# Backward transforms of two frequencies in the two column halves, and the end of a spectral convolution fused with its inverse

## The chip, the cores and the metric

The kernel runs on the 8 NeuronCores of one Trainium2 chip. A core has five engines that run their own instruction streams and wait for each other on semaphores: TensorE (matmuls, with a weight load ahead of each), VectorE, ScalarE, GpSimd and SyncE. SyncE, ScalarE and GpSimd also issue DMA transfers, which all run on the same 16 DMA engines of the core. Four images are shared among the cores, two cores to an image; the two cores of an image do the same work but for which 64 of the 128 output channels the last layer computes. The metric is the device time of the slowest core, in microseconds (us); lower is better.

## The reference, cut to what matters

The network is a two-layer metaformer on `x[4, 128, 64, 64]`. The change touches only the last step of the last layer, the spectral unit (STU): a causal convolution over the 4096 tokens with 16 filters, done by transforms, with mixing matrices over the channels, plus an autoregressive part and the residual.

```python
def _stu_conv(phi, u, n):                      # n = 8192
    sgn = jnp.where(jnp.arange(sl) % 2 == 0, 1.0, -1.0)[None, :, None]
    Vf = jnp.fft.rfft(phi, n=n, axis=0)
    Uf_p = jnp.fft.rfft(u, n=n, axis=1)
    Uf_m = jnp.fft.rfft(u * sgn, n=n, axis=1)
    U_plus = jnp.fft.irfft(Vf[None, :, :, None] * Uf_p[:, :, None, :], n=n, axis=1)[:, :sl]
    U_minus = jnp.fft.irfft(Vf[None, :, :, None] * Uf_m[:, :, None, :], n=n, axis=1)[:, :sl]
    return U_plus, U_minus * sgn
def _compute_spectral(u, sigma, phi, Mpp, Mpm):
    U_plus, U_minus = _stu_conv(phi, u, PADDED_SL)
    s = sigma ** 0.25
    return (jnp.einsum('btkd,k,kde->bte', U_plus, s, Mpp)
            + jnp.einsum('btkd,k,kde->bte', U_minus, s, Mpm))
...
t = t + _L1_ffn_ref(_ln_t(t), ...)             # four lengths T, T/2, T/4, T/8, one chosen by its weight
```

## The kernel before, in words

The stages run one behind the other: a normalisation and a state-space scan (the first half of the time), a mixture of experts, four line-by-line convolution sweeps, and at the end the spectral unit: `spectral_stage` and `inverse_stage`, which the change touches. The transform of 4096 tokens is split in 32 frequencies `FREQS` (64 planes, real and imaginary) by 128 points.

`spectral_stage` works in 8 chunks of 4 frequencies; a chunk holds two *transforms* of two frequencies each (`STEP` = 2), so there are 16 transforms, numbered 0 to 15. For each chunk TensorE does, in one instruction stream that is written out by the loops of `tensor`:

- `forward` (L1831, L1833): the transform along 128 points, two per chunk, one chunk ahead;
- `make` (L1846), 32 product steps `m`: matrices times transformed input, each step 8 matmuls of 128 rows by 32 columns by 256, into one of four PSUM buffers (`product_bank`). ScalarE evicts the even steps (L1953) and VectorE the odd ones (L1923) into `product[g % 2]`, which is `first_products` or `products` in SBUF;
- `mix` (L1863), 64 groups of 4 matmuls: the products of the chunk before, two groups behind each product step. Eight groups fill a half of `y_bank`, which VectorE copies to `y` (`keep_y`, L1980), eight copies for a chunk. The 64 groups of the last chunk come behind its 32 steps, with nothing beside them;
- `backward` (L1876, L1878): the inverse transform of one transform's two frequencies, for each frequency two matmuls of 128 rows by 64 columns by 256 that accumulate in `back_bank[0:64, i]`. They stand behind steps 9 and 29 of a chunk; transforms 0 to 12 lie in the loop, 13 in the middle of the last mixing, 14 and 15 at the end. ScalarE evicts each (`keep_back`, L1945).

Between `mix` and `backward` the y of a transform goes through DRAM to be turned: SyncE's queue issues four small stores (`move_y`, L1769), waits for all, and issues four loads (`load_y`, L1778). SyncE does everything of one transform in order: the table `inv` (L1785), the y out and in, then `store` (L1791), which writes the backward result of the transform before to `yhat` in DRAM. For transform 15 ScalarE issues half of the y transfers.

A matmul of fp32 shows as two records (passes) in the trace, each with its weight load, so a backward is 8 passes.

At the end `yhat` is read as rows (plane by channel half, 128 rows of 32 channels by 128 points): 104 rows early (`load_rows`, L1799, `EARLY_PLANES` = 52 planes, the transforms 0 to 12) into space of `first_products`, and the other 24 by `inverse_stage` (L2027), behind the barrier between the two stages. Ahead of that barrier GpSimd loads `own` (L1910), the residual with the autoregressive part, in four transfers, which it starts when the y of transform 15 has come in. `inverse_stage` then does 8 matmuls of 128 rows by 64 columns by 512 (L2044), alternating the two halves of the partitions, VectorE adds (L2054), and SyncE and ScalarE store the output (L2022).

What sets the order: no scheduler; each engine's stream is written by hand, with `FORWARD_AT = (5, 13)` and `BACKWARD_AT = {9: 1, 29: 2}` as the steps behind which the transforms stand.

## Time and profile before

| | |
|---|---|
| time, median of 3 runs | 2174.68 us (2173.73 to 2227.45) |
| the profiled execution | 2172.63 us, span of its slowest core (core 0) 2170.8 us |
| spans of the 8 cores | 2156.4 to 2170.8 us |
| TensorE busy | 1844.4 us, 85% |
| VectorE busy | 1470.0 us, 68% |
| ScalarE busy | 1042.8 us, 48% |
| GpSimd busy | 802.6 us, 37% |
| HBM | read 96.00 MB, written 20.97 MB, mean 54 GB/s |

All times of the trace are microseconds from the span's start on core 0. The spectral unit's loop over the chunks runs from about 1750 to 2098, the last mixing and the last transforms to about 2142, the inverse from 2154 to the end. "Idle before" in brackets is how long the engine stood still ahead of an instruction and what it waited for; "issue" there is a wait for nothing that the profile shows. PEclk is the granted share of TensorE's full clock.

### The profile page before, as it was taken

The page shows a single profiled execution, that of the slowest core. Times are in us where ns is not written, and L with a number is a line of the kernel's source. Part 1 is how long each engine was busy: PE and PEld are TensorE (multiplying, and loading weights), DVE is VectorE, ACT ScalarE, POOL GpSimd, SP SyncE. Part 2 cuts the span into 40 slices and gives each one's busy share as a digit, 9 for nine tenths or more (in the row PEclk, how much of TensorE's full clock was granted, in tenths as well). Part 3 has the DMA queues.
Part 4 walks back from the last instruction along what each step waited for, and adds up shares of the span by engine and source line. Part 5 has one row for each costly group of instructions (what it writes and reads, how often), then busy time and mean ns, then how long its engine had stood idle before and what let it go on. Part 6 is the DMA issues. An engine that isn't in the chain of part 4 may idle for free. (4 is left out here: it accounts for less than half of the span.)

```text
span 2170.8 us, 63067 instructions; the slowest of 8 cores (2156.4 to 2170.8 us)
## 1 busy us (share of the span) xinstructions
PE 1844.4 (85%) x27598; PEld 1196.5 (55%) x27598; DVE 1470.0 (68%) x2850; ACT 1042.8 (48%) x1615; POOL 802.6 (37%) x655
## 2 busy tenths in 40 slices
PE   6688888888888888778986999989999889999982
PEld 2344444444444444324466888878888456665651
DVE  3699999999999999947846444455556344454440
ACT  4689999999999999621131000060000343443430
POOL 0388888888888888810024000000122000000000
PEclk8799999999999999988987999999999999999996
DMA  2322222222222222130031020020000432222123
GB/s 71 88 69 69 69 69 69 69 69 71 77 69 69 72 73 73 29 111 1 1 104 41 3 66 4 4 47 3 3 4 3 112 106 66 68 58 60 42 61 86
DMA packets 86751, 121.03 MB, mean 56 GB/s; under 512 B 26026, under 2 KB 50858, under 8 KB 85291
## 3 DMA queue, kind: packets, MB, share of 16 engines
q1 hardware_dynamic: 68419, 87.50, 15.6%
q10 hardware_dynamic: 17736, 28.45, 4.6%
q8 instruction: 216, 3.54, 0.7%
q0 software_dynamic: 320, 1.05, 0.2%
q14 instruction: 60, 0.49, 0.1%
HBM read 96.00 MB, written 20.97 MB: 54 GB/s over the span
## 5 line engine op out<-in xcount | busy, mean ns | idle before, releaser
L883 POOL TENSOR_TENSOR mamba_h<-mamba_h,mamba_c_rep 128x512 f32<-128x512 f32 x512 | 635.9, 1277 | 126.3 <-DVE mamba_carry L768 125.7
L779 DVE TENSOR_TENSOR_SCAN mamba_h<-mamba_decay,mamba_carry,mamba_inject 128x512 f32<-128x512 f32 x512 | 628.9, 1270 | 36.0 <-ACT mamba_decay L672 30.7
L1369 PE MATMUL sweep_bank<-sweep_state,sweep_taps 128*128 128x64 bf16 x13500 | 459.1, 194 | 57.5 <-DVE sweep_state L1467 25.5
L1369 PEld LDWEIGHTS sweep_bank<-sweep_state,sweep_taps 128*128 128x128 bf16 x13500 | 427.8, 98 | 89.4 <-DVE sweep_state L1467 69.1
L484 PEld LDWEIGHTS mamba_inject<-sb_ident,mamba_prod 128*128 128x128 f32 x2048 | 247.1, 147 | 351.3 <-DVE mamba_h L779 231.4
L484 PE MATMUL mamba_inject<-sb_ident,mamba_prod 128*128 128x128 f32 x2048 | 329.2, 290 | 100.8 <-DVE mamba_h L779 90.4
L672 ACT ACTIVATE mamba_decay<-mamba_dt_rep,sb_a_log 128x512 f32<-128x512 f32 x512 | 350.7, 710 | 50.6 <-DMA mamba_dt_rep<-dt_kept 27.2
L1846 PE MATMUL spectral_product_bank<-spectral_x,sb_matrices 128*32 128x256 f32 x4096 | 264.7, 381 | 0.8 <-DVE spectral_x L1970 0.8
L662 ACT ACTIVATE mamba_prod<-mamba_dtu_t,mamba_b_t 128x256 f32<-128x256 f32 x512 | 234.7, 495 | 5.5 <-PE mamba_inject L484 5.1
L1467 DVE SCALAR_TENSOR_TENSOR sweep_state<-sweep_bank,wide 128x64 bf16<-128x64 f32 x250 | 60.1, 241 | 241.2 <-PE sweep_bank L1369 241.2
L1910 POOL DMA_DIRECT2D first_products<-own_kept x4 | 2.8, 696 | 463.7 <-DMA spectral_y_t<-y_within 454.2
L499 PE MATMUL mamba_y_bank<-mamba_h,sb_sum_sel 128*32 128x512 f32 x1024 | 152.2, 670 | 6.7 <-POOL mamba_h L883 6.7
L757 DVE TENSOR_TENSOR mamba_prod<-mamba_dtu_t,mamba_held 128x1024 f32<-128x1024 f32 x128 | 153.4, 1199 | 5.0 <-ACT mamba_dtu_t L650 5.0
L1539 POOL TENSOR_TENSOR sweep_taps_rest<-sb_sweep,sweep_taps 128x1152 f32<-128x1152 f32 x4 | 9.5, 2374 | 380.4 <-ACT sweep_taps L1496 380.4
L1846 PEld LDWEIGHTS spectral_product_bank<-spectral_x,sb_matrices 128*32 128x32 f32 x4096 | 116.1, 110 | 61.5 <-issue 11.3
L435 PE MATMUL mamba_front<-mamba_x_in,sb_conv_w 128*128 128x512 f32 x256 | 135.0, 618 | 1.1 <-DVE sb_a_log L818 1.1
L1923 DVE COPY products<-spectral_product_bank 128x512 f32<-128x512 f32 x64 | 68.6, 1072 | 87.5 <-PE spectral_product_bank L1846 87.5
L1923 DVE COPY first_products<-spectral_product_bank 128x512 f32<-128x512 f32 x64 | 69.1, 1080 | 85.0 <-PE spectral_product_bank L1846 84.8
L1953 ACT ACTIVATE first_products<-spectral_product_bank 128x512 f32<-128x512 f32 x64 | 70.9, 1108 | 108.3 <-PE spectral_product_bank L1846 108.3
L1953 ACT ACTIVATE products<-spectral_product_bank 128x512 f32<-128x512 f32 x64 | 70.4, 1099 | 102.3 <-PE spectral_product_bank L1846 102.3
L1574 POOL TENSOR_TENSOR x_sb<-x_sb,wide 128x64 f32<-128x64 f32 x64 | 30.7, 481 | 234.9 <-DVEq L1460 132.4
L204 ACT ACTIVATE norm_t_unused<-norm_t_bias 128x1 f32<-128x1 f32 x2 | 0.4, 203 | 243.8 <-DVE norm_t_bias L245 243.8
(258 smaller groups left out, 2287.9 us busy)
## 6 DMA issues: line engine op xcount, KB each, us to landing
mamba_dt_rep<-dt_kept SPq DMA_DIRECT2D x128, 256.0 KB, 4.3
mamba_c_rep<-c_kept ACTq DMA_DIRECT2D x64, 256.0 KB, 3.7
dt_kept<-mamba_dt SPq DMA_DIRECT2D x16, 512.0 KB, 2.8
sweep_table<-in_forward SPq DMA_DIRECT2D x2, 3072.0 KB, 14.7
fwd<-in_forward ACTq DMA_DIRECT2D x16, 384.0 KB, 4.4
spectral_inv<-in_backward SPq DMA_DIRECT2D x16, 384.0 KB, 3.5
sweep_raw<-in_m_all SPq DMA_DIRECT2D x4, 1024.0 KB, 12.4
uhat<-products SPq DMA_DIRECT2D x3, 1024.0 KB, 7.0
```

The source lines that it names most:

```text
L435: mm = nc.tensor.matmul(front[:, half], conv_in[:, j, half * C:(half + 1) * C], x_in[:, q % 2, q // 2, j:j + NT], start=(j == 0), stop=(j ...
L484: mm = nc.tensor.transpose(inject[:, (GROUPS * U + n) % 3, C * t:C * (t + 1)], prod[:, j % 2, t, k].rearrange("p n c -> p (n c)"), consts[ ...
L499: mm = nc.tensor.matmul(y_bank[32 * k:32 * (k + 1), half], w["sum_sel"][:], h[:, state_at(U, PARTS * b + k)], start=False, stop=(j == QUAD ...
L662: nc.scalar.activation(prod[:, j % 2, t, :, part], dtu_by_32[:, t], ACT.Identity, scale=b_t[:, q % 2, t, n:n + 1]).then_inc(prod_act, 1)
L672: nc.scalar.activation(decay[:, (GROUPS * U + n) % DECAYS], dt_rep[:, k], ACT.Exp, scale=neg_a[:, n:n + 1]).then_inc(decayed, 1)
L757: nc.vector.tensor_tensor(prod[:, j % 2, t].rearrange("p k n c -> p n k c"), dtu_t[:, t].unsqueeze(1).to_broadcast(lanes).rearrange("p n ( ...
L779: nc.vector.tensor_tensor_scan(h[:, state_at(U, n)], decay[:, (GROUPS * U + n) % DECAYS], inject[:, (GROUPS * U + n) % 3], carry[:, v, n:n ...
L883: nc.gpsimd.tensor_tensor(h[:, at], h[:, at], c_rep[:, U % 2, j], ALU.mult).then_inc(weighed, 1)
L1369: mm = nc.tensor.matmul(out, taps[:, k % 2, q, j], state[:, slot, part, j:j + SIDE], start=False, stop=(part == 2 and j == KERNEL - 1))
L1846: mm = nc.tensor.matmul(product_bank[QS * tile:QS * (tile + 1), n % BANKS, e], matrices[:, EACH * m + e], x[:, g % 2, tile], start=True, s ...
L1923: copy(product[g % 2][:, :, EACH * m:EACH * (m + 1)].rearrange("q f e -> q e f"), product_bank[:, n % BANKS]).then_inc(kept, 1)
L1953: keep(act, lambda out, src: nc.scalar.activation(out, src, ACT.Copy), g, m, kept_act)
```

## The change

*Column halves.* `backward` writes the two frequencies of a transform to the two halves of the partitions (`back_bank[OUT * i:OUT * (i + 1)]`), which are the two column halves of TensorE's array, and takes them in turns: part 0 of both, then part 1 of both. `back` and its eviction become 128 partitions by 256 and not 64 by 512; `store` becomes two transfers, one for each frequency.

*The last chunk.* While chunk 7's products are made, the mixing of chunk 6 goes at eight groups to three steps (`LAST_PACE`), so that it is through behind step 23, and the copies of its y stand behind the steps that `LAST_KEEPS_AT` names.

*Loads.* Early rows are now 96 (transforms 0 to 11), issued by SyncE behind the y loads of transform 13. `own` is loaded by ScalarE behind its keep of step 26, and no longer by GpSimd. ScalarE issues half of the y transfers of transform 14 as well as of 15.

*Fused inverse.* `inverse_stage` is gone: its work stands in `spectral_stage`, without a barrier, with PSUM space of `product_bank`. The inverse is split by rows: `invert_early` takes the 96 early rows, behind the last mixing and ahead of backward 14; `invert_late` adds the 32 others behind backward 15. These come in four loads (`load_late`), one for each of the transforms 12 to 15, when its store has landed.

The diff, cut to its core:

```diff
-EARLY_PLANES = PLANES - 3 * PAIR_PLANES
+EARLY_PLANES = PLANES - 4 * PAIR_PLANES
...
+    LAST_PACE = 3
+    LAST_KEEPS_AT = {3: 0, 7: 1, 9: 2, 13: 3, 15: 4, 19: 5, 21: 6, 25: 7}
+    OWN_LOAD_AT = 26
+    EARLY = TRANSFORMS - 4
+    EARLY_ROWS = 2 * EARLY_PLANES
...
-        back = s.sb("back", [OUT, 2, STEP, 2, C])
+        back = s.sb("back", [STEP * OUT, 2, 2, C])
+        out_bank = product_bank[:].rearrange("p b e q -> p b (e q)")
-        back_bank = s.ps("back_bank", [C, STEP, 2, C])
+        back_bank = s.ps("back_bank", [STEP * OUT, 2, C])
...
             def store(g):
                 sp.wait_ge(back_kept, g + 1)
+                for i in range(STEP):
+                    first = 2 * (STEP * g + i)
+                    sp.dma_start(yhat_dram[first:first + 2].rearrange("r e n -> e r n"),
+                                 back[OUT * i:OUT * (i + 1), g % 2]).then_inc(stored[g % 2], 16)
...
+            def load_late(g):
+                sp.wait_ge(stored[g % 2], 16 * STEP * (g // 2 + 1))
+                planes = slice(2 * STEP * g, 2 * STEP * (g + 1))
+                sp.dma_start(rows[4 * STEP * g:4 * STEP * (g + 1)],
+                             yhat_dram[planes].rearrange("p (x e) n -> (p x) e n", x=2)).then_inc(late_loaded, 16)
...
             for g in range(TRANSFORMS):
                 load_inv(g)
-                if g == TRANSFORMS - 2:
-                    load_rows()
-                if g == TRANSFORMS - 1:
+                if g >= TRANSFORMS - 2:
                     move_y(sp, sp.dma_start, g, range(TILES // 2))
                     load_y(sp, sp.dma_start, g, range(STEP // 2))
                 else:
                     move_y(sp, sp.dma_start, g)
                     load_y(sp, sp.dma_start, g)
+                if g == TRANSFORMS - 3:
+                    load_rows()
                 if g:
                     store(g - 1)
+            load_late(EARLY)
+            load_late(EARLY + 1)
             store(TRANSFORMS - 1)
-            for k in range(2):
-                sp.wait_ge(stored[k], 16 * TRANSFORMS // 2)
+            load_late(EARLY + 2)
+            load_late(EARLY + 3)
+            store_out(sp, sp.dma_start, 0)
...
-                for i in range(STEP):
-                    nc.tensor.matmul(back_bank[0:OUT, i], y_t[:, k, i, 0], inv[:, k, i, 1:3], start=True, stop=False,
-                                     skip_group_check=True)
-                    mm = nc.tensor.matmul(back_bank[0:OUT, i], y_t[:, k, i, 1], inv[:, k, i, 0:2], start=False,
-                                          stop=True, skip_group_check=True)
+                for part in range(2):
+                    for i in range(STEP):
+                        mm = nc.tensor.matmul(back_bank[OUT * i:OUT * (i + 1)], y_t[:, k, i, part],
+                                              inv[:, k, i, 1 - part:3 - part], start=(part == 0), stop=(part == 1),
+                                              skip_group_check=True)
...
+            def invert_late():
+                pe.wait_ge(late_loaded, 16 * (TRANSFORMS - EARLY))
+                for c in range(OUT_CHUNKS):
+                    for side in range(2):
+                        first = CH * (OUT_CHUNKS * side + c)
+                        mm = nc.tensor.matmul(out_bank[64 * side:64 * (side + 1), c], inverse[EARLY_ROWS:],
+                                              rows[EARLY_ROWS:, first:first + CH], start=False, stop=True,
+                                              skip_group_check=True)
+                    mm.then_inc(transformed, 1)
...
+                    if g == CHUNKS - 1:
+                        for c in range(min(GROUPS, TOGETHER * m // LAST_PACE),
+                                       min(GROUPS, TOGETHER * (m + 1) // LAST_PACE)):
                             mix(g - 1, c)
...
+            invert_early()
             backward(TRANSFORMS - 2)
             backward(TRANSFORMS - 1)
+            invert_late()
```

What it does to the order is seen at three places. TensorE, from the last product steps (`spectral_product_bank<-spectral_x`) to the last backward that lies between mixing; before:

```order
L1846 MATMUL spectral_product_bank<-spectral_x,sb_matrices 32x256 x8
L1863 MATMUL spectral_y_bank<-first_products,mixer 4x64 x8
L1846 MATMUL spectral_product_bank<-spectral_x,sb_matrices 32x256 x8
L1863 MATMUL spectral_y_bank<-first_products,mixer 4x64 x8
L1863 MATMUL spectral_y_bank<-products,mixer 4x64 x128
L1876 MATMUL spectral_back_bank<-spectral_inv,spectral_y_t 64x256
L1878 MATMUL spectral_back_bank<-spectral_inv,spectral_y_t 64x256
L1876 MATMUL spectral_back_bank<-spectral_inv,spectral_y_t 64x256
L1878 MATMUL spectral_back_bank<-spectral_inv,spectral_y_t 64x256
L1863 MATMUL spectral_y_bank<-products,mixer 4x64 x128
```

The same place on TensorE now (L1880 is `make`, L1897 `mix`, L1911 `backward`, L1922 and L1931 the two parts of the inverse, which write `product_bank`), to the end of its work:

```order
L1897 MATMUL spectral_y_bank<-first_products,mixer 4x64 x12
L1880 MATMUL spectral_product_bank<-spectral_x,sb_matrices 32x256 x48
L1911 MATMUL spectral_back_bank<-spectral_inv,spectral_y_t 64x256 x4
L1880 MATMUL spectral_product_bank<-spectral_x,sb_matrices 32x256 x16
L1897 MATMUL spectral_y_bank<-products,mixer 4x64 x128
L1911 MATMUL spectral_back_bank<-spectral_inv,spectral_y_t 64x256 x4
L1897 MATMUL spectral_y_bank<-products,mixer 4x64 x128
L1922 MATMUL spectral_product_bank<-first_products,sb_inverse 64x512 x8
L1911 MATMUL spectral_back_bank<-spectral_inv,spectral_y_t 64x256 x8
L1931 MATMUL spectral_product_bank<-first_products,sb_inverse 64x512 x8
```

Before, the last two product steps still carried two groups of chunk 6's mixing (8 matmuls from `first_products`); now the last eight steps carry none. The inverse stands in the same stream, half of it ahead of backward 14.

SyncE's queue, from the store of transform 12 (`yhat<-spectral_back`) on; before:

```order
L1791 DMA yhat<-spectral_back 64x4x128
L1785 DMA spectral_inv<-in_backward 128x2x384
L1799 DMA first_products<-yhat 104x4096
L1769 DMA y_within<-spectral_y 4x32x64 x4
L1778 DMA spectral_y_t<-y_within 64x2x64 x4
L1791 DMA yhat<-spectral_back 64x4x128
L1785 DMA spectral_inv<-in_backward 128x2x384
L1769 DMA y_within<-spectral_y 4x32x64 x2
L1778 DMA spectral_y_t<-y_within 64x2x64 x2
L1791 DMA yhat<-spectral_back 64x4x128 x2
```

SyncE now, from the y loads of transform 13 to the store of transform 15; behind it stand two more late loads and the output's stores:

```order
L1801 DMA spectral_y_t<-y_within 64x2x64 x4
L1823 DMA first_products<-yhat 96x4096
L1815 DMA yhat<-spectral_back 64x2x128 x2
L1808 DMA spectral_inv<-in_backward 128x2x384
L1792 DMA y_within<-spectral_y 4x32x64 x2
L1801 DMA spectral_y_t<-y_within 64x2x64 x2
L1815 DMA yhat<-spectral_back 64x2x128 x2
L1808 DMA spectral_inv<-in_backward 128x2x384
L1792 DMA y_within<-spectral_y 4x32x64 x2
L1801 DMA spectral_y_t<-y_within 64x2x64 x2
L1815 DMA yhat<-spectral_back 64x2x128 x2
L1829 DMA first_products<-yhat 8x4096 x2
```

The early rows (104x4096, now 96x4096) moved ahead of the store of transform 12 and the table of 14, directly behind the y loads of 13; the y transfers of 14 are two and two, and the late loads (8x4096) stand between the last stores.

ScalarE, from the keeps of chunk 7's steps 12 to 30 (`products<-spectral_product_bank`) on; before:

```order
L1945 ACTIVATE spectral_back<-spectral_back_bank 64x512
L1953 ACTIVATE products<-spectral_product_bank 128x2x256 x10
L1945 ACTIVATE spectral_back<-spectral_back_bank 64x512 x2
L1769 DMA y_within<-spectral_y 4x32x64 x2
L1778 DMA spectral_y_t<-y_within 64x2x64 x2
L1945 ACTIVATE spectral_back<-spectral_back_bank 64x512 x2
```

ScalarE now (L2010 is the keep, L1993 the eviction of a backward):

```order
L1993 ACTIVATE spectral_back<-spectral_back_bank 128x256
L2010 ACTIVATE products<-spectral_product_bank 128x2x256 x8
L2001 DMA first_products<-own_kept 32x16x128 x4
L2010 ACTIVATE products<-spectral_product_bank 128x2x256 x2
L1993 ACTIVATE spectral_back<-spectral_back_bank 128x256
L1792 DMA y_within<-spectral_y 4x32x64 x2
L1993 ACTIVATE spectral_back<-spectral_back_bank 128x256
L1801 DMA spectral_y_t<-y_within 64x2x64 x2
L1792 DMA y_within<-spectral_y 4x32x64 x2
L1801 DMA spectral_y_t<-y_within 64x2x64 x2
L1993 ACTIVATE spectral_back<-spectral_back_bank 128x256 x2
L1784 DMA out<-first_products 32x8x128 x4
```

The four loads of `own` stand ahead of the keeps of steps 28 and 30, and the y of transform 14 is moved between the evictions of 12 and 13.

## Rows read from the trace of the kernel before

**Rows 1.** Busy time of each engine by stretch: loop, and behind the last product.

```profile
core 0: us, PE busy (x) PEld busy (x) DVE busy (x) ACT busy (x) POOL busy (x), PEclk, DMA share, GB/s
2000.00:2050.00 50.00, 48.67 (x1224) 31.67 (x1220) 25.59 (x31) 21.34 (x21) 0.00 (x0) 1.00 0.15 37
2095.00:2124.00 29.00, 12.92 (x513) 9.37 (x516) 5.68 (x8) 2.11 (x3) 0.00 (x0) 0.82 0.40 93
```

**Rows 2.** Timeline, TensorE: start, us, engine line op names count [idle before].

```profile
2069.41 0.62 PE L1876 MATMUL spectral_back_bank<-spectral_inv,spectral_y_t 128*64 128x256 f32 x2 [1.72 <-issue]
...
2071.25 1.07 PE L1846 MATMUL spectral_product_bank<-spectral_x,sb_matrices 128*32 128x256 f32 x16
...
2093.18 0.62 PE L1876 MATMUL spectral_back_bank<-spectral_inv,spectral_y_t 128*64 128x256 f32 x2
...
2095.02 1.07 PE L1846 MATMUL spectral_product_bank<-spectral_x,sb_matrices 128*32 128x256 f32 x16
```

**Rows 3.** Groups of instructions: count, busy, mean ns of one, idle before.

```profile
L1923 DVE COPY products<-spectral_product_bank 128x512 f32<-128x512 f32 x64 | 68.6, 1072 | 87.5 <-PE spectral_product_bank L1846 87.5
...
L1615 PE MATMUL tokens_bank<-wide,sb_m_u 128*64 128x512 f32 (+2 forms) x48 | 11.1, 593 | 1.9 <-PEq L84 1.9
...
L2044 PE MATMUL inverse_bank<-first_products,sb_inverse 128*64 128x512 f32 x16 | 6.5, 992 | 17.6 <-DMA first_products<-yhat 17.6
```

**Rows 4.** Timeline, product steps with no mixing (chunk 0).

```profile
1752.29 5.39 PE L1846 MATMUL spectral_product_bank<-spectral_x,sb_matrices 128*32 128x256 f32 x96 [0.78 <-DVE spectral_x L1970]
```

**Rows 5.** Timeline, the y of transform 13.

```profile
2098.11 0.66 DVE L1980 COPY spectral_y<-spectral_y_bank 128x512 f32<-128x512 f32 x1
...
2098.80 3.64 SPq L1769 DMA_DIRECT2D y_within<-spectral_y  x4
...
2106.18 2.45 SPq L1778 DMA_DIRECT2D spectral_y_t<-y_within  x4
...
2110.19 1.08 PE L1876 MATMUL spectral_back_bank<-spectral_inv,spectral_y_t 128*64 128x256 f32 x2 [6.60 <-issue]
```

**Rows 6.** Timeline, early rows, the y of 14 and 15.

```profile
2111.19 0.32 SPq L1799 DMA_DIRECT2D first_products<-yhat  x1
2111.55 5.97 SPq L1769 DMA_DIRECT2D y_within<-spectral_y  x4
...
2123.84 3.41 SPq L1778 DMA_DIRECT2D spectral_y_t<-y_within  x4
...
2123.86 2.32 PE L1863 MATMUL spectral_y_bank<-products,mixer 128*4 128x64 f32 x80 [7.33 <-issue]
...
2129.07 2.17 SPq L1769 DMA_DIRECT2D y_within<-spectral_y  x2
...
2135.32 1.17 SPq L1778 DMA_DIRECT2D spectral_y_t<-y_within  x2
...
2138.35 1.08 PE L1876 MATMUL spectral_back_bank<-spectral_inv,spectral_y_t 128*64 128x256 f32 x2 [4.38 <-DMA spectral_y_t<-y_within]
```

**Rows 7.** Busy time by stretch, inside the load of early rows.

```profile
2112.00:2120.00 8.00, 4.53 (x181) 3.08 (x179) 1.38 (x2) 0.59 (x1) 0.00 (x0) 0.88 0.82 192
```

**Rows 8.** Timeline, the end.

```profile
2141.68 0.59 ACT L1945 ACTIVATE spectral_back<-spectral_back_bank 64x512 f32<-64x512 f32 x1 [4.21 <-PE spectral_back_bank L1878]
...
2150.52 0.66 POOL L1910 DMA_DIRECT2D first_products<-own_kept  x1 [3.02 <-issue]
...
2154.40 0.31 SPq L2027 DMA_DIRECT2D first_products<-yhat  x1
...
2159.20 6.54 PE L2044 MATMUL inverse_bank<-first_products,sb_inverse 128*64 128x512 f32 x16 [17.57 <-DMA first_products<-yhat]
```

**Rows 9.** DMA issues: ns min/median/max and count; then size and landing.

```profile
L1597 SPq DMA_DIRECT2D rows<-u_kept x4: 331/567/2621, 1709.6 to 1711.2; - x4
...
L1791 SPq DMA_DIRECT2D yhat<-spectral_back x16: 600/602/611, 1838.6 to 2142.3; - x16
...
yhat<-spectral_back SPq DMA_DIRECT2D x16, 128.0 KB, 2.5
```

More of the change, by code:

```diff
@@ L1701, in spectral_stage @@
 def spectral_stage(nc, tag, w, matrices, mixer, product, by_plane, fwd, fwd_loaded, uhat_dram, uhat_stored, y_dram,
-                   yhat_dram, own_dram, rows, rows_loaded, own, own_loaded):
+                   yhat_dram, own_dram, rows, rows_loaded, own, own_loaded, inverse, inverse_loaded, mask_col, out_dram,
+                   out_stored):
     HALF = 64
@@ L1732, in spectral_stage @@
     LOAD_AT = (8, 16)
+    LAST_PACE = 3
[3 more added lines that the diff above has]
+    EARLY_ROWS = 2 * EARLY_PLANES
+    OUT_CHUNKS = OUT * LEN // (2 * 64 * NT)
+    CH = NT // 128
     DIRECT = TRANSFORMS // SPANS
@@ L1761, in spectral_stage, with store_out @@
         zeroed = s.sem("zeroed")
+        late_loaded = s.sem("late_loaded")
+        transformed = s.sem("transformed")
+        added = s.sem("added")
         block = ctx.enter_context(nc.Block())
+        def store_out(eng, dma_start, xx):
+            for c in range(0, OUT_CHUNKS, 2):
+                eng.wait_ge(added, c + 2)
+                for side in range(2):
+                    first = X_EACH * xx + CH * (OUT_CHUNKS * side + c)
+                    at = 64 * side + BLOCKS * xx
+                    dma_start(out_dram[first:first + 2 * CH].rearrange("c (j t) -> j c t", j=BLOCKS),
+                              own[at:at + BLOCKS, CH * c:CH * (c + 2)]).then_inc(out_stored, 16)
         def move_y(eng, dma_start, g, tiles=range(TILES)):
@@ L1943, in keep_back, with load_own @@
                 if g >= 2:
-                    act.wait_ge(stored[g % 2], 16 * (g // 2))
-                nc.scalar.activation(back[:, g % 2], back_bank[0:OUT], ACT.Copy).then_inc(back_kept, 1)
+                    act.wait_ge(stored[g % 2], 16 * STEP * (g // 2))
+                nc.scalar.activation(back[:, g % 2], back_bank[:], ACT.Copy).then_inc(back_kept, 1)
+            def load_own():
+                act.wait_ge(mixed, KEEPS * (CHUNKS - 1))
+                for side in range(2):
+                    for xx in range(2):
+                        first = X_EACH * xx + X_EACH // 2 * side
+                        at = 64 * side + BLOCKS * xx
+                        nc.scalar.dma_start(own[at:at + BLOCKS], own_dram[first:first + X_EACH // 2].rearrange(
+                            "c (j t) -> j c t", j=BLOCKS)).then_inc(own_loaded, 16)
             for g in range(2, 2 * PARTS_OF_CHUNK):
@@ L1960, in _ @@
             keep_back(TRANSFORMS - 1)
+            store_out(act, nc.scalar.dma_start, 1)
         @block.vector
@@ L2052, in _ @@
+            dve.wait_ge(own_loaded, 64)
+            for c in range(OUT_CHUNKS):
                 dve.wait_ge(transformed, c + 1)
-                tile = x[:, CH * c:CH * (c + 1)]
-                nc.vector.scalar_tensor_tensor(out=tile, in0=bank[:, c].rearrange("p (c t) -> p c t", c=CH),
-                                               scalar=w["mask_col"][:, 0:1], in1=tile, op0=ALU.mult,
+                tile = own[:, CH * c:CH * (c + 1)]
+                nc.vector.scalar_tensor_tensor(out=tile, in0=out_bank[:, c].rearrange("p (c t) -> p c t", c=CH),
+                                               scalar=mask_col[:, 0:1], in1=tile, op0=ALU.mult,
@@ L2165, in metaformer @@
         spectral_stage(nc, "spectral", a, small["matrices"], mixer, (first_products, products), by_plane, fwd, fwd_loaded,
-                       uhat_dram, uhat_stored, y_dram, yhat_dram, own_dram, rows, planes_loaded, own, own_loaded)
-        inverse_stage(nc, "inverse", small, inverse_loaded, rows, planes_loaded, own, own_loaded, yhat_dram, out, out_stored)
+                       uhat_dram, uhat_stored, y_dram, yhat_dram, own_dram, rows, planes_loaded, own, own_loaded,
+                       small["inverse"], inverse_loaded, small["mask_col"], out, out_stored)
 def kernel(**inputs):
```

83 lines of the change are left out of this document (23 added, 60 removed).

## The prediction, made before the changed kernel was run

> **What bounds the kernel now.** I read the table of stretches first. In the loop over the chunks TensorE is busy 48.67 of 50 us at a granted clock of 1.00, so there a TensorE microsecond is a microsecond of the span; in the 29 us behind the last product it is busy 12.92 and the clock has sunk to 0.82 [rows 1]. So two stretches have to be read, each with its own limit.
>
> The loop, from the timeline: one backward transform keeps TensorE from 2093.18 to 2095.02, 1.84 us, in the middle of product work [rows 2]. The end is a chain of transfers. The last y of chunk 6 is copied at 2098.11 to 2098.77, moved out at 2098.80, loaded back from 2106.18, and the backward transform of it starts at 2110.19 [rows 5]. Then the load of early rows (104 rows of 16 KB) is issued at 2111.19, the y of the next transform is queued behind it on SP, and both that y (load at 2123.84) and TensorE's mixing (idle 7.33 us until 2123.86) go on 12.65 us later [rows 6]. The last backward starts at 2138.35, its eviction is at 2141.68, yet the late load goes out only at 2154.40: GpSimd still issues the last load of `own` at 2150.52 and the stage's closing barrier waits for it. The inverse starts at 2159.20; from there to the end of the span are 11.6 us [rows 6, 8].
>
> **The sum.** It is made against the profiled execution, 2172.63 us with a span of 2170.8; the median of the runs shown is 2174.68, 2.05 us more. I carry the old trace's times along and subtract at the end what the loop saved before chunk 7.
>
> *Column halves in the loop.* The four matmuls of a backward are eight passes of 256 columns; 1.84 us is eight passes of 0.213 with 0.13 of draining. Now the two frequencies write opposite partition halves, alternately. That this overlaps is seen in two places: the 48 passes of 512 columns of L1615, whose matmuls alternate halves, would be 48 x 0.427 = 20.5 us in line and take 11.1; the inverse's 16, at the lower clock 13.7 in line, take 6.5 [rows 3]. Four steps of 0.213 and 0.13 of draining are 0.98 us, so each transform saves 0.86. Thirteen lie in the loop: eleven ahead of chunk 7's second half save 9.5 us (transforms 0 to 10), two within chunk 7 save 1.7. The waits for y ahead of a backward, such as 1.72 us at 2069.41 [rows 2], are counted from a copy behind the transform before, so they neither shrink nor grow. Bounds: no overlap saves 0; at most 1.84 each goes.
>
> *Chunk 7.* A product step alone takes 0.865 us (5.39 us for 96 passes, six steps, the last 0.2 of it draining) [rows 4]. From 2071.25 to 2093.18 twenty steps with forty mixing groups took 21.93 us [rows 2], so a group costs (21.93 - 17.3)/40 = 0.116. By the new pace steps 0 to 9 carry 26 groups and not 20, 0.7 us more, which the 1.72 us wait covers: backward 11 still starts at 2069.41 and ends at 2070.39. Steps 10 to 23 with 38 groups: 14 x 0.865 + 38 x 0.116 = 16.5, so step 24 starts at 2086.9 and step 25 ends at 2088.6. VectorE then keeps it (1.1 [rows 3]) and copies the last y of chunk 6 (0.66 [rows 5]): 2090.4, where it was 2098.77. Steps 24 to 31 carry no mixing, so no work is lost.
>
> *`own` on ScalarE.* Its four loads stand behind the keep of step 26. Queued behind them are the keeps of steps 28 and 30, which only the final mixing waits for: the four product buffers let steps 27 to 31 go on. One issue costs between 0.33 and 2.62 us (the loads of rows, the nearest in shape) [rows 9], four between 1.3 and 10.5; I take 2.3, the median. Up to about 3 us nothing shows, as VectorE's keep of step 31 ends later. The megabyte flies beside the y moves of transform 13; below nothing is not possible, above it is 5 us (what the y moves of 14 lost beside the early rows: 12.3 us from issue to load, against 7.4 for those of 13 [rows 5, 6]). Other queue, small rows: I take 1.0.
>
> *To the early rows.* From the y copy's end to the end of the y load's issue are 2108.63 - 2098.77 = 9.86 us [rows 5]. So the load of 96 early rows, now behind it on SP, goes out at 2090.4 + 9.86 + 1.0 = 2101.3.
>
> *Through the early rows.* Until the y of 14 could be loaded it took 12.65 us. In that flood 0.82 of the sixteen engines were busy and moved 192 GB/s [rows 7]: 13 engines, and 104 rows are eight on each of 13. The 1664 KB take 8.7 us at that rate. 96 rows are six on each of sixteen, 6.5 us, 2.2 less; if only bytes count it is 0.7 less. I take 2.2. Now the store of transform 12 and the table of 14 (512 KB) stand between these rows and the y moves: 2.6 us at the same rate. 12.65 - 2.2 + 2.6 = 13.0: y moved at 2114.3.
>
> The Trainium skill (DMA: Bandwidth & Descriptors, on why a DMA increments its semaphore by 16) says that a transfer is split over the largest number up to 16 that divides the outermost sizes, which is 13 for 104 rows and 16 for 96. The row's 0.82 agrees. By this rule the sum is the one made here, by bytes alone it is 1.5 us longer.
>
> *To the last backward.* From y moved to the next y move it took 2129.07 - 2123.84 = 5.23, of which 3.41 issued four loads [rows 6]. Now SP issues two (1.17), since ScalarE issues the others, and the store is two transfers and not one (0.6 more [rows 9]): 1.17 + 1.82 + 0.6. From there to the load 6.25, to the backward 3.03 [rows 6], as before. In all 12.9: backward 15 starts at 2127.2, where it was 2138.35.
>
> TensorE's second half of mixing and the early part of the inverse lie under this. It mixes from about 2104, stops for the flood as before (at most to 2114), and the last y copy is then ready at 2117, just before SP comes to move it (2117.9). The early inverse, 6.5 us, and backward 14 end near 2125, 2 us before they would hurt.
>
> *From the last backward to the end.* Its eviction began 3.33 us after it [rows 6, 8]: eight passes of about 0.42, double the loop's 0.213, the lower clock level (1.2 GHz). Four steps are 1.7. The copy, half as long per partition: 0.4. Two store issues, the last landing 2.5 after its issue [rows 9]: 3.2. The last late load: old 4.8 us from issue to TensorE for 24 rows [rows 8]; eight rows need one 16 KB packet per engine and not two, 1.1 less by the flood's 8.7/8: 3.7, between 2.5 (the stores) and 4.8. No barrier and no GpSimd. Then 11.6 as before, since 32 rows of contraction stream the same 512 columns: the early half earns nothing here. In all 20.6, where it was 32.45. The end comes at 2147.8.
>
> Less 9.5: a span of 2138.3, 32.5 less. That is 2140.1 us for this execution, 2142.2 against the median; 11.2 from the halves in the loop, 21.3 from the end.
>
> **The rivals.**
> *The flood leaves the path.* If the y of 14 gets through beside the early rows as that of 13 did (7.4 us), it saves 5 to 6, and the end comes near 2136. For: half of it now goes by ScalarE's queue. Against: y shared its engines with the flood in the old trace and waited.
>
> *The halves don't overlap.* Then 11.2 in the loop and 1.7 at the end come back: 2155. Against are both cases in [rows 3].
>
> *Chunk 7 collides.* TensorE idled 7.33 us in the mixing, where no semaphore stands, while the flood ran [rows 6]. The loads of `own` now run under chunk 7's last steps. If they hold it as long, or if y 13 loses the full 5, the end comes at 2146 to 2150.
>
> *Slower than before: switching halves drains TensorE.* Each backward switches halves at each of its four matmuls. The gains in the end remain (21.3), so thirteen backwards have to grow by 1.64 us each, 0.41 a switch, before the time is worse; at 0.6 a switch (2.4 each) it is 31 us, and the time 2184. For it: going in and out of a backward already costs 0.13 of draining. Against: L1615 switches 23 times, and its 11.1 us are 0.9 above the 10.2 of 24 steps, 0.04 a switch [rows 3].
>
> By the Trainium skill (TensorEngine Tiling (Array Packing), Key Properties) a change of tiling mode drains the engine, a change of tile within a mode does not; both halves are one mode. The trace agrees in L1615. Were every switch such a drain, the time would be that of this rival.
>
> **How the numbers follow.** The forecast as summed (2137 to 2147) has 0.62. The flood off the path 0.13, with half of that reaching below 2135; no overlap 0.10; the collision 0.11; drains 0.04. The likeliest gives 2142 us. The range takes the forecast, the flood off the path and the collision, and stops short of most of the no-overlap case: 2131 to 2155. A gain of over 2% (about what a measurement of this kernel can tell from no change) needs 2131.2, which only a hidden flood together with a late load at its lower bound reaches: 0.11. Slower by over 2% needs 2218, beyond even drains at 0.6: 0.02. Within 2%: 0.87.
>
> **What would show it.** Right: a backward of 0.98 us in the loop; the last y copy of chunk 6 some 8 us ahead of where it stood to chunk 7's start; early rows issued once, 10 us sooner; no GpSimd in the end; some 20 us from the last backward's start to the end. Wrong: a backward above 1.3 us; TensorE idle in steps 26 to 31; a y of 14 that is moved in under 9 us behind the early rows, or in over 16; the early inverse ending behind the last y load, which puts TensorE's 6.5 us on the path.

## The result and the profile after

The changed kernel takes 2151.32 us, median of 20 runs (2145.24 to 2253.55); the kernel before took 2175.57 on the same chip. The ratio is 0.9893, 95% interval 0.9879 to 0.9908: 1.1% faster, by about 24 us where 32.5 were forecast. By the bound of 2% it is no change that counts as faster. The profiled execution took 2154.04 us, its slowest core (core 4) 2152.0.

Whatever the kernel, in some executions some cores pass 100 us and more of the loop at a granted clock of 0.81 and need about 350 us and more for it; so below the stages are compared by their lengths on each core, and the table gives means over all eight.

| stage (us, mean of 8 cores) | before | forecast | after | after, second chip |
|---|---|---|---|---|
| start of the span to the first product step | 1746.8 | unchanged | 1749.8 | 1749.7 |
| first to last product step | 344.0 | 11.2 less | 334.3 | 335.9 |
| last product step to the end | 73.1 | 21.3 less | 57.0 | 56.6 |
| move of the y of 13 to the issue of the early rows | 12.3 | 10.9 | 11.6 | 11.7 |
| early rows to the y of 14 moved | | 13.0 | 12.3 | 12.0 |
| y of 14 moved to the last backward | | 12.9 | 14.2 | 14.0 |
| last backward to the end | 32.2 | 20.6 | 23.2 | 23.1 |

The first line is not touched by the change; it lies between 1746.8 and 1754.9 in the profiles of all the kernels here. Now the same views as before, of core 4. First busy time by stretch, which answers to [rows 1], with the late inverse as a third stretch:

```profile
core 4: us, PE busy (x) PEld busy (x) DVE busy (x) ACT busy (x) POOL busy (x), PEclk, DMA share, GB/s
1990.00:2040.00 50.00, 48.72 (x1280) 31.95 (x1276) 26.64 (x32) 21.91 (x22) 0.00 (x0) 1.00 0.19 49
2093.00:2115.00 22.00, 12.50 (x520) 10.66 (x520) 5.81 (x8) 1.84 (x4) 0.00 (x0) 0.81 0.59 144
2139.00:2147.00 8.00, 7.09 (x16) 1.69 (x16) 2.37 (x4) 0.00 (x0) 0.00 (x0) 0.50 0.19 43
```

The loop is TensorE's as before; in the stretch behind it the DMA engines are half as busy again (0.59 where it was 0.40); the late inverse runs wholly at a clock of 0.50, the lower level (1.2 GHz).

The timeline of a backward transform in the loop ([rows 2]):

```profile
2049.62 1.08 PE L1911 MATMUL spectral_back_bank<-spectral_inv,spectral_y_t 128*64 128x256 f32 x8 [0.84 <-issue]
2050.63 1.07 PE L1880 MATMUL spectral_product_bank<-spectral_x,sb_matrices 128*32 128x256 f32 x16
```

From its start to the next product step are 1.01 us, where it was 1.84. The timeline behind the loop ([rows 5, 6]), first of SyncE and ScalarE's queue, then of TensorE:

```profile
2087.29 4.80 ACTq L2001 DMA_DIRECT2D first_products<-own_kept  x4
...
2088.10 3.32 SPq L1792 DMA_DIRECT2D y_within<-spectral_y  x4
2097.81 3.52 SPq L1801 DMA_DIRECT2D spectral_y_t<-y_within  x4
2101.44 1.03 SPq L1823 DMA_DIRECT2D first_products<-yhat  x1
...
2106.36 1.90 SPq L1792 DMA_DIRECT2D y_within<-spectral_y  x2
2114.90 1.20 SPq L1801 DMA_DIRECT2D spectral_y_t<-y_within  x2
...
2118.61 2.73 SPq L1792 DMA_DIRECT2D y_within<-spectral_y  x2
2125.34 1.46 SPq L1801 DMA_DIRECT2D spectral_y_t<-y_within  x2
...
2094.30 2.85 PE L1897 MATMUL spectral_y_bank<-products,mixer 128*4 128x64 f32 x184 [1.61 <-ACT products L2010]
...
2113.01 2.11 PE L1897 MATMUL spectral_y_bank<-products,mixer 128*4 128x64 f32 x80 [2.65 <-issue]
```

The early rows go out once, on this core 13.3 us behind the move of the y of 13 (11.6 on the mean). ScalarE's four issues of `own` took 4.80 us, and TensorE waited 1.61 us for the keep behind them. The last backward and the end are read from the chain of waits (start, us, what), which answers to [rows 8]:

```profile
2128.93 1.99 PE spectral_back_bank L1911 x8
...
2130.94 0.39 ACT spectral_back L1993
...
2131.35 0.58 SPq L1815
...
2131.98 3.98 DMA yhat<-spectral_back
...
2135.97 3.73 DMA first_products<-yhat
...
2139.75 7.12 PE spectral_product_bank L1931 x16
```

GpSimd and the barrier are gone from the end. The store of 15 landed 3.98 us behind its second issue, where 2.5 had been taken.

### The profile page after: what moved, and what is told of

It reads as the page before. It is cut to its first block and busy times, and to the rows that moved or that the text cites. A ratio compares the mean times of both kernels' runs of the same rounds, so it can differ in the third digit from the quotient of the medians.

```text
span 2152.0 us, 63105 instructions; the slowest of 8 cores (2130.4 to 2152.0 us)
## 1 busy us (share of the span) xinstructions
PE 1833.7 (85%) x27614; PEld 1191.2 (55%) x27614; DVE 1469.2 (68%) x2850; ACT 1039.3 (48%) x1615; POOL 800.5 (37%) x651
## 5 line engine op out<-in xcount | busy, mean ns | idle before, releaser
L779 DVE TENSOR_TENSOR_SCAN mamba_h<-mamba_decay,mamba_carry,mamba_inject 128x512 f32<-128x512 f32 x512 | 628.4, 1266 | 38.5 <-ACT mamba_decay L672 31.7
L1880 PE MATMUL spectral_product_bank<-spectral_x,sb_matrices 128*32 128x256 f32 x4096 | 264.0, 382 | 0.8 <-DVE spectral_x L2032 0.8
L1880 PEld LDWEIGHTS spectral_product_bank<-spectral_x,sb_matrices 128*32 128x32 f32 x4096 | 116.9, 111 | 62.4 <-issue 11.5
L2010 ACT ACTIVATE first_products<-spectral_product_bank 128x512 f32<-128x512 f32 x64 | 70.9, 1107 | 106.5 <-PE spectral_product_bank L1880 106.5
L2010 ACT ACTIVATE products<-spectral_product_bank 128x512 f32<-128x512 f32 x64 | 70.3, 1102 | 100.8 <-PE spectral_product_bank L1880 100.8
```

The costliest lines, as they stand in the source:

```text
L779: nc.vector.tensor_tensor_scan(h[:, state_at(U, n)], decay[:, (GROUPS * U + n) % DECAYS], inject[:, (GROUPS * U + n) % 3], carry[:, v, n:n ...
L1880: mm = nc.tensor.matmul(product_bank[QS * tile:QS * (tile + 1), n % BANKS, e], matrices[:, EACH * m + e], x[:, g % 2, tile], start=True, s ...
L2010: keep(act, lambda out, src: nc.scalar.activation(out, src, ACT.Copy), g, m, kept_act)
```

## The experiments

All are compared with the stages of the table; "the end" is the stretch behind the last product step, 57.0 and 56.6 us in the two profiles of the changed kernel. The ratios are against the kernel before on the same chip. Those of the kernels built on the changed one have intervals that all overlap with its own (0.9879 to 0.9908), so which of them is the fastest is not told by the times, and what an edit does is read from the stages. The new pace of chunk 7 and the y transfers of 14 in two queues weren't run each alone.

**The halves alone, and all but the halves.**

```diff
 e1, on the kernel before: only
+mm = matmul(back_bank[OUT * i:OUT * (i + 1)], y_t[:, k, i, part], inv[:, k, i, 1 - part:3 - part], ...)
+sp.dma_start(yhat_dram[first:first + 2]..., back[OUT * i:OUT * (i + 1), g % 2])   # two stores
 e2, on the changed kernel: the old backward and its one store
```

> The kernel before with nothing but the column halves (backward, its bank, its eviction, the store in two). The theory, that a backward in the loop costs TensorE 1.04 us where it cost 1.84: the loop from the first to the last product step is 10 us shorter than before (344.0 us, mean of the cores, to 334), the last backward's eviction comes 1.3 us sooner behind its start, and the whole is 11 to 13 us less than before. The rival, that waits for y ahead of the backwards take the gain back: the loop is shorter by under 5 us.

> The changed kernel with the backward, its bank, its eviction and its store as they were before; the last chunk, the loads and the fused inverse stay changed. If halves and end add up, it stands 10 to 13 us above the changed kernel (about 2163) and the stretch from the last product step to the end is within 2 us of the changed kernel's 57.0. If the shorter backward also lets the end's transfers start better, it stands 15 us above.

e1: ratio 0.9943 (0.9921 to 0.9965), 12 us less; the loop takes 336.0 us instead of 344.0, the end 74.1 instead of 73.1. So by the stages it is 7 us less: 8 of the theory's 10 in the loop, and not the rival's under 5; the last eviction comes 1.5 us sooner behind its backward. e2: ratio 0.9904 (0.9880 to 0.9927); its loop is back at 345.2, but its end takes only 54.6. One line of the trace by source line (count, ns min/median/max, first and last start), core 3 of the kernel before, the changed one and e2, shows the loop:

```profile
L1846 PE MATMUL spectral_product_bank<-spectral_x,sb_matrices x4096: 379/379/636, 1740.6 to 2086.0; 128*32 128x256 f32 x196
```

```profile
L1880 PE MATMUL spectral_product_bank<-spectral_x,sb_matrices x4096: 379/379/636, 1755.0 to 2086.7; 128*32 128x256 f32 x196
```

```profile
L1879 PE MATMUL spectral_product_bank<-spectral_x,sb_matrices x4096: 379/379/632, 1750.0 to 2094.9; 128*32 128x256 f32 x196
```

345.4, 331.7 and 344.9 us. So the halves are worth 8 to 11 us in the loop, and 1 to 2.4 of that come back behind it. The times agree less well: without the halves 11 us more were expected, and the two ratios lie 0.1% apart with 0.3% of uncertainty. The gain in the loop is shown by the stages, not by the time.

**The changed kernel again, on another chip.**

> The changed kernel as it is, beside the others of this call on one chip. Theory: the loop takes 334 us from the first product step to the last and the end behind it 57 us as in its own trace, 0.989 of the kernel before. Rival: the two halves cost throttling somewhere on a busier chip (one core of another run had a loop of 356 us at a granted clock of 0.81), and the ratio is then above 0.992.

Ratio 0.9853 (0.9792 to 0.9914); loop 335.9, end 56.6. The theory holds.

**GpSimd's wait in the kernel before.**

```diff
-            pool.wait_ge(y_loaded[1], 16 * 2 * STEP * (TRANSFORMS // 2))
```

> The kernel before, but GpSimd's four loads of own wait only for the mixing of chunk 6 and not for the y of transform 15, so they are done some 25 us ahead of the barrier. The theory, that the barrier between the stages waited for GpSimd: the late load goes out 3 to 4 us behind the last store's landing, 8 us less in all. The rival, that the loads now beside the y of 13 delay it as much: 3 us less or nothing.

By the time nothing can be told (0.9991, 0.9957 to 1.0025); by the stages the end is 66.6 us instead of 73.1, nearer to the theory. The timeline of core 0 answers to [rows 8]:

```profile
2109.41 0.65 POOL L1909 DMA_DIRECT2D first_products<-own_kept  x1 [3.45 <-issue]
```

```profile
2144.75 0.31 SPq L2026 DMA_DIRECT2D first_products<-yhat  x1
```

Counted from the first product step the last `own` is issued 34 us sooner on this core, and the late load waits for it no more: from the last backward to the late load are 7.1 us instead of 16.1 (means of 8 cores). The last store has landed 6.6 us behind the last backward, so the barrier itself costs no more than 0.5. But the last backward comes 2.3 us later, 1.1 of it ahead of the early rows and 1.5 behind them, where the loads now lie beside the y of 13 and 14. Of the 16 us by which the changed kernel's end is shorter, 6.6 are had by this one line.

**Where `own` and the early rows lie.**

```diff
 e12: load_own() off ScalarE, and
+        def _(pool):
+            pool.wait_ge(y_loaded[0], 16 * 2 * STEP * (TRANSFORMS // 2))   # y of 14
+            ... the four loads of own
 e5: load_rows() off SyncE, load_own() off ScalarE, and
+        def _(pool):
+            pool.wait_ge(mixed, KEEPS * (CHUNKS - 1)); pool.wait_ge(stored[k], 16 * STEP * (EARLY // 2))
+            ... the early rows, then the four loads of own
```

> The changed kernel with the four own loads on GpSimd, once the y of 14 is loaded, instead of on ScalarE in the last part of the loop. Theory, by the prediction's price of 1.0 us for these loads ahead of the y of 13: from the move of the y of 13 to the issue of the early rows 10.6 us instead of 11.6, and the end no more than 1 us shorter. Rival: they cost far more there, through the y of 13 (moved to loaded 9.7 us, where 7.4 was the time without them), through 1.6 us in which TensorE waited for a ScalarE that was issuing, and through 2 to 5 us in which TensorE waits for nothing that the profile names while the DMA engines are busy; the last backward transform then comes 4 to 8 us sooner behind the last product step, unless the own loads cost the y of 15 as much.

> The changed kernel with the load of the early rows and then the own loads issued by GpSimd, as soon as chunk 6 is mixed and twelve backward results are stored, so that SyncE goes from the loads of the y of 13 straight to the moves of the y of 14, and ScalarE issues no own loads. Theory: y of 14 was moved 12.2 us after the issue of the early rows because its packets queued behind theirs (DMA share 0.5 to 0.8 there); with the early rows some 13 us sooner they are through when y of 14 is ready, and the end is 5 to 6 us shorter than in the changed kernel (57 to about 51.5), and ScalarE's 4.8 us of issuing and the 1.6 us that TensorE waited for it go too. Rival: the rows now run while the y of 13 is moved and loaded, the backward transform of 13 stalls the second mixing by 5 us or more, and the end is no shorter than 56 us.

e12: ratio 0.9829 (0.9774 to 0.9883). From the move of the y of 13 to the early rows 10.3 us instead of 11.6, its way from move to load 7.0 instead of 8.7. The last backward comes 0.8 us sooner, but the end is 58.5 us: the last loads of `own` now lie beside the store of 15 and the late load, which take 2.5 us more. The price in the prediction, 1.0, was near. The timeline of core 4:

```profile
2086.26 3.39 SPq L1792 DMA_DIRECT2D y_within<-spectral_y  x4
2092.48 3.17 SPq L1801 DMA_DIRECT2D spectral_y_t<-y_within  x4
...
2125.42 5.76 SPq L1829 DMA_DIRECT2D first_products<-yhat  x2
```

e5: ratio 0.9866 (0.9805 to 0.9927), end 57.8. With the flood out of its way the y of 14 took 5.7 us from move to load instead of 8.6, so the early rows do stand on the path; but the y of 13 took 13.1 instead of 8.7, and its backward came 5.3 us later behind the last product step. The rival holds. Core 0:

```profile
2092.59 3.36 SPq L1792 DMA_DIRECT2D y_within<-spectral_y  x4
...
2106.67 3.43 SPq L1801 DMA_DIRECT2D spectral_y_t<-y_within  x4
...
2113.07 1.97 PE L1901 MATMUL spectral_back_bank<-spectral_inv,spectral_y_t 128*64 128x256 f32 x8 [5.61 <-issue]
```

**The landing of the last store.**

```diff
 e7: store 15 split: half 0 on SyncE, half 1 on ScalarE behind its eviction
 e4: -            store(TRANSFORMS - 1)
      load_late(EARLY + 2)
     +            store(TRANSFORMS - 1)
```

> The changed kernel with the two 64 KB stores of the last backward transform on two queues, the first on SyncE's, the second on ScalarE's. Theory: the store of 15 landed 3.98 us behind its second issue, against 2.48 for the one store of 128 KB in the kernel without halves, because the two follow each other on one queue; on two queues the second is issued 0.6 us sooner and lands in about 2.5, so the late inverse starts 1.5 to 2 us sooner behind the last backward transform (10.8 us in the changed kernel, then about 9). Rival: the landing belongs to the two transfers themselves, wherever they are issued, and only the 0.6 us of the issue go.

> The changed kernel, with the late load of transform 14 issued ahead of the store of 15 and not right behind it. In the changed kernel the store of 15 is seen to land 4.0 us after its second issue, where a store took 2.5 before. If the late load of 14 behind it on the same queue holds it, it lands after 2.5 and the time is 1.5 us less (2149.8). If the store takes so long by itself, nothing changes (2151.3), or it is up to 1 us longer where SyncE waits for the store of 14.

e7: ratio 0.9880 (0.9779 to 0.9982), end 57.2; the store landed in 4.75 us (mean of 8 cores; 3.9 in the changed kernel), so one queue is not the cause. e4: ratio 0.9903 (0.9868 to 0.9939), end 58.5; the store landed in 5.3, worse with the late load of 14 ahead of it. Both theories fall. The chains of core 4 of e7, e4 and e2:

```profile
2129.27 4.49 DMA yhat<-spectral_back
```

```profile
2132.44 4.81 DMA yhat<-spectral_back
```

```profile
2133.48 2.48 DMA yhat<-spectral_back
```

One might think that the store of 15 follows the store of 14 too closely, 4.0 to 4.3 us behind it in the changed kernel. e1 speaks against that: there it follows 3.5 to 3.8 us behind, and landed in 2.1 us on all eight cores. The timeline of e1's core 4 (the two halves of 14 and of 15 in one line) and its DMA issues (count, size, median us to landing):

```profile
2140.06 4.82 SPq L1792 DMA_DIRECT2D yhat<-spectral_back  x4
```

```profile
yhat<-spectral_back SPq DMA_DIRECT2D x4, 64.0 KB, 2.1
```

What stands between the two stores in the changed kernel and not in e1 is the late loads of 12 and 13. Core 4 of the changed kernel:

```profile
2127.04 1.25 SPq L1815 DMA_DIRECT2D yhat<-spectral_back  x2
2128.34 0.82 SPq L1829 DMA_DIRECT2D first_products<-yhat  x2
2131.35 1.23 SPq L1815 DMA_DIRECT2D yhat<-spectral_back  x2
```

In the trace a transfer counts its semaphore up in 16 pieces, as its parts land. Of the 32 pieces of the store of 15, which is two transfers, 16 come by 2134.1, 2.1 us behind its second issue, and the other 16 from 2135.20 to 2135.95, behind the last piece of the late load of 13 at 2134.9. So it is on all eight cores: at least half of the pieces are there within 2.1 us, and the last one comes 0.7 to 1.1 us behind the last of that load. In e2 the store comes 3.7 to 4.1 us behind the second late load's issue on six cores and lands in 2.5 to 2.7; on the two cores where it comes 2.1 to 2.2 behind, it lands in 4.1 and 4.4. With one late load more ahead of it (e4) the last piece comes 0.4 behind the load of 14. Where both loads had landed before the store's second issue, on all cores of e8 (below), it landed in 2.1 us. So late loads that are still under way hold up to half of the store; the changed kernel with these two loads behind the store of 15 wasn't run. They are under way so late because they stand behind the store of 14, which is late by its place in two queues: its backward was done at 2120.4, but ScalarE evicts it behind its load of the y of 15 (eviction at 2126.63), and SyncE's store stands behind the same load. Moving the eviction wasn't tried either.

The Trainium skill (DMA: Bandwidth & Descriptors, Queues, rings and completion order) says that a transfer's increment of its semaphore lands only after every earlier write of that DMA engine, across its queues. By it the late loads, where they share an engine with the store, hold back its landing whichever queue issued it, as in e7. The trace agrees in the half that is late; which engine moved what, it doesn't show.

**SyncE's order before the last y.**

```diff
 for g == TRANSFORMS - 1:
+   move_y(sp, ...)
+   store(g - 2); load_inv(g)          # stood ahead of the move
    load_y(sp, ...)
```

> The changed kernel with SyncE's half of the moves of the y of 15 ahead of the store of 13 and of the table of 15, and those two behind it, in the time in which the y of 15 travels. Theory: the y of 15 was copied at 22.0 us behind the last product step, ScalarE issued its half at once and SyncE 2.1 us later, behind 2.5 us of other issues; the last backward transform comes 2 us sooner (33.5 to 31.5 us behind the last product step), and the end with it. Rival: the y of 15 was late for TensorE, which waited for instructions in the second mixing, and its packets travel no faster; less than 0.7 us are gained.

Ratio 0.9803 (0.9720 to 0.9886). The last backward comes 31.7 us behind the last product step instead of 33.7 (mean of the two profiles), the end is 54.2 us; on the four cores whose loop took under 344 us 32.6 and 55.5. So 1.1 to 2.0 us are gained where the theory said 2 and the rival under 0.7, a part being handed back: the wait ahead of the move shrank by 1.6 us and the way by 0.8, but from load to backward it took 4.4 us instead of 3.5, now that the table of 15 flies beside the load. Core 4:

```profile
2128.97 0.79 SPq L1792 DMA_DIRECT2D y_within<-spectral_y  x2
2129.81 2.85 SPq L1815 DMA_DIRECT2D yhat<-spectral_back  x2
2132.70 1.50 SPq L1808 DMA_DIRECT2D spectral_inv<-in_backward  x1
2134.91 1.43 SPq L1801 DMA_DIRECT2D spectral_y_t<-y_within  x2
```

**The clock of the end.**

```diff
 invert_early(); backward(TRANSFORMS - 2)
+fill(16)                               # e9: 8
 backward(TRANSFORMS - 1)
+fill(16)                               # e9: 9
 invert_late()
```

> The changed kernel with 16 extra matmuls of 512 columns, whose results nobody reads, ahead of the backward transform of 15 and 16 ahead of the late inverse, in time that TensorE spent waiting (8.6 and 8.8 us). At the upper clock one takes 0.43 us (half of the 0.89 us that two of them side by side take in the late inverse at a granted clock of 0.5), 6.8 us for 16; at the lower 13.6. Theory: the late inverse took 7.09 us instead of 3.5 and the last backward transform 1.98 instead of 1.08 because the engine had stood still before them; kept at work, both run at the upper clock and the end is 3 to 4.5 us shorter. Rival: the clock falls all the same, the fillers take 13.6 us each time, and the end is 5 to 10 us longer.

> The changed kernel with 8 extra matmuls of 512 columns, whose results nobody reads, ahead of the backward transform of 15 and 9 ahead of the late inverse. In the run with 16 and 16 one took 0.85 us at a granted clock of 1.00, so that the two lots lasted 5 us longer than the waits that they were to fill, but the late inverse behind them took 3.65 us and the last backward transform 1.03. Theory: 8 and 9 of them (6.8 and 7.7 us) fit into the waits of 8.3 and 9.4 us, the clock stays up, and the end behind the last product step is 53 to 54 us instead of 57. Rival: the idle stretches left between are enough for the clock to fall, the fillers take twice as long, and the end is 57 us or more.

e8: end 65.7 us (63.6 on the six cores whose loop took under 350), time 2189.59 (too scattered for a ratio). The end is as long as the rival says, but not for its reason: on four of the eight cores the clock stayed up and the late inverse took 3.65 us, as the theory says (3.9 to 5.8 on the others); yet the fillers took twice their price, which was wrong: a lone matmul of 512 columns takes 0.85 us at a clock of 1.00, and two side by side in opposite halves hardly more (the late inverse's eight matmuls, recorded as 16, in 3.65 us). Core 4, a busy stretch (columns as above) and the timeline:

```profile
2130.00:2135.00 5.00, 5.00 (x13) 1.64 (x12) 0.00 (x0) 0.00 (x0) 0.00 (x0) 1.00 0.39 79
```

```profile
2128.73 13.90 PE L1958 MATMUL spectral_x_bank<-first_products,sb_inverse 96*64 96x512 f32 x32
...
2142.56 3.65 PE L1931 MATMUL spectral_product_bank<-first_products,sb_inverse 32*64 32x512 f32 x16
```

e9: ratio 0.9805 (0.9718 to 0.9892), end 55.0 us, from the last backward to the end 20.8 instead of 23.1. Half of what the theory asked: on three of the four cores whose fillers reached up to the late inverse it took 3.65 us; on the fourth (5.13, behind a wait of only 0.31) and on the four where TensorE stood still 2.0 to 2.5 us before it (4.8 to 6.1) the clock fell within it. Cores 0 and 4:

```profile
2125.96 3.65 PE L1931 MATMUL spectral_product_bank<-first_products,sb_inverse 32*64 32x512 f32 x16 [0.18 <-DMA first_products<-yhat]
```

```profile
2122.76 4.97 PE L1931 MATMUL spectral_product_bank<-first_products,sb_inverse 32*64 32x512 f32 x16 [2.04 <-DMA first_products<-yhat]
```

**Both together** (the edits of e10 and e9, with 6 and 9 fillers).

> Both of the former two in one, with 6 extra matmuls ahead of the backward transform of 15 and 9 ahead of the late inverse. Theory: they add up, and the end is 51 to 52 us instead of 57, the kernel about 2146 us where the changed one takes 2152. Rival: what SyncE gains is lost where the fillers now last longer than the shorter wait; no shorter than with the fillers alone.

Ratio 0.9850 (0.9759 to 0.9941); the end is 52.5 us, the shortest of all, 4.1 to 4.5 less than in the changed kernel, where 5 to 6 were expected: they nearly add up. In its profile two cores passed the loop in 370 us, and by the times it can't be told from the others; that it is the faster kernel is not shown.

## Why the prediction missed by 9 us, step by step

The forecast was 2142.2 in a range of 2131 to 2155; the time is 2151.3, inside the range. It lies next to the 2146 to 2150 of the rival in which chunk 7 collides, but that is chance: the loads of `own` held TensorE for 0.5 us and cost the y of 13 1.3, not 7 or 5, as the pieces below show. By means over the cores the span shrank by 22.8 us where 32.5 were forecast. Of the 9.7 missing, 3.0 lie ahead of the first product step, where runs scatter by 8; 1.5 in the loop; 5.2 in the end.

- **Column halves**: right. 0.98 us was forecast, 1.01 measured (1.84 before); thirteen times 0.83 are 10.8, the loop gave 8 to 11. The 1.01 leaves no room for a drain at a change of half, so the rival that was slower falls. The Trainium skill (TensorEngine Tiling (Array Packing), Key Properties) says that a change of mode drains the engine, not a change of tile; the 1.01 agrees.
- **Chunk 7 and `own` on ScalarE**: the last y of chunk 6 is copied 35.0 us behind chunk 7's first step, 42.5 before: 7.6 sooner where 8.4 were summed. The price of the flight was near, 1.0 forecast, 1.3 shown by e12, and not the rival's 5. The four issues took 4.8 us, not 2.3, beyond the 3 up to which nothing was to show; TensorE waited for ScalarE 1.7 us on the mean behind the last product step, where it had not waited before. But 1.2 of that are there in e5 and e12 too, where ScalarE issues no `own`: the issues cost 0.5, and the rest came with the change without being in the sum. From move to early rows it took 11.6 instead of 10.9.
- **Through the early rows**: near, 12.3 where 13.0 was forecast. The flood stays on the path, so the rival without it falls, and e5 shows why it gains nothing in front: the y of 13 then pays 4.4 us for the 2.9 that the y of 14 gains. A busy stretch of core 4 behind the issue of the 96 rows, columns as above:

```profile
2103.00:2109.00 6.00, 5.11 (x132) 4.07 (x136) 0.69 (x1) 0.38 (x1) 0.00 (x0) 0.50 0.90 254
```

0.90 of the engines moved 254 GB/s, where 104 rows kept 0.82 busy at 192 [rows 7]. By the Trainium skill (DMA: Bandwidth & Descriptors, on why a DMA increments its semaphore by 16) 96 rows spread over all sixteen engines and 104 over thirteen; the trace agrees, though other transfers fly in that stretch too.

- **To the last backward**: 14.2 instead of 12.9, in three pieces of about 0.4 us each, the wait for SyncE, the way of y and the load. That SyncE comes to the move only at 2117.9, just behind the last copy, was taken as harmless; e10 shows that SyncE was the last to come, by 1.6 us. So the 2.5 to 5.5 us in which TensorE again stood still in the second half of the mixing, for nothing that the profile shows, lay under this; what it waits for there stays open.
- **From the last backward to the end**: the step that failed by most, 23.2 instead of 20.6. The landing of 2.5 us was the median of the loop, where no late load flies; here it took 3.9 on the mean, as the late loads of 12 and 13, which the change itself puts ahead of the store, hold half of it. The inverse's 11.6 was carried over from an execution in which the clock was partly up (6.54 us for the matmuls); here it is 12.25, with 7.09. The rest is 0.3 of eviction and backward and 0.3 of the late load, 4.0 for 3.7.

## To carry to other kernels

Where an end is a chain of small transfers, each instruction in a queue ahead of the next link counts, and a load that needn't be early, issued just ahead of the last store, holds that store's landing. A landing time may be taken only from a place where the same traffic flies beside it. When a load is moved off the end, ask whose way it lies on instead: here `own` cost 1.3 us ahead of the early rows in its new place, 9 ahead of the late load in the old one, and 2.5 behind the last backward in a third.

## What was not expected

Two stores of 64 KB land in 2.1 us or in 5 by whether loads issued ahead of them are still under way. With work that nobody reads, part of TensorE's clock at the end can be had back, 2.3 us of the stretch behind the last backward on the mean: the late inverse takes 7.09 us at 0.50 and 3.65 at 1.00.
